# Cross-attention and product-key experts: one head a tile built as an outer sum on GpSimd, and new instruction orders

### Which function is being tuned?

```python
x = x + attention(layernorm(x), ctx_1024)         # 16 heads of 8, 64 context rows
h = layernorm(x); x_norm = rms(h) * norm_w
q = (x_norm @ wq).reshape(B, T, 8, 2, 128)
sim = einsum('bthpd,hkpd->pbthk', q, keys)        # 8 routing heads, 2 sides, 32 keys
s1, i1 = top_k(sim[0], 16); s2, i2 = top_k(sim[1], 16)
final_scores, pk = top_k(s1[..., :, None] + s2[..., None, :], 16)   # of 32 x 32 pairs
hidden = gelu(x_norm @ expert_down[final_idx]) * relu(final_scores)
x = x + hidden @ expert_up[final_idx]             # summed over 8 heads x 16 experts
```

### What does the change do?

Head 7 of each tile no longer goes through `pair`, `find_below` and `lower`: GpSimd forms its 1024 sums from the similarities (`outer`), VectorE zeroes those under the cut (`mask`) while GpSimd waits (`resume`), and `add_kept` goes on from there. ScalarE keeps heads 4, 5 and 6 of every tile, 12 in all where it kept 11, and VectorE adds 16 where it took 21. The keys are folded with their 32 columns as weights, four matmuls to a bank's partitions, then copied and turned. The first MAX8 of a head looks at 21 candidates, and the margin goes into the cut. Rounding of `spread` moves from ScalarE to GpSimd, `gelu` runs in halves with its table fetched ahead, context and keys' weights come in one load on ScalarE's queue, the filler matmuls fall from 22 to 13, and the bank places and the orders of all engines are new.

```diff
+FEW = [(0, 1, 0, 8), (1, 3, 0, 4), (4, 4, 0, 1)]
+FEWER = sum(ni * nj for _, ni, _, nj in FEW)
...
-ACT_HEADS = ((1, 4, 6), (1, 4, 6), (1, 4, 6), (1, 4))
-DVE_HEADS = tuple(tuple(h for h in range(RH) if h not in a) for a in ACT_HEADS)
-DVE_LAST = (3, 5, 2, 0)
...
+PAIRED = [7, 7, 7, 7]
+OUTER = [[7], [7], [7], [7]]
+ALONE = [[4], [4], [4], [4]]
+MORE = [[5, 6], [5, 6], [5, 6], [5, 6]]
+SUMMED = [[2, 3, 1, 0], [3, 0, 1, 2], [1, 3, 0, 2], [2, 1, 0, 3]]
+GATHERS = [2, 2, 2, 2]
...
 KEEP_WARM = {
-    ('attnT', 3): 2, ('kv', 0): 1, ('kv', 1): 3, ('norm', 2): 2, ('pairs', 0, 2): 1, ('pairs', 1, 6): 1,
-    ('pairs', 1, 7): 1, ('pairs', 2, 6): 1, ('probs', 0, 0): 1, ('q', 0): 1, ('q', 1): 1, ('scores', 0, 0): 1,
-    ('sims', 2): 1, ('simsT', 1, 0): 4, ('simsT', 1, 1): 1,
+    ("kv", 0): 3, ("q", 1): 2, ("q", 2): 2, ("scores", 1, 0): 3, ("y", 1): 3,
 }
...
+            def fold_keys(part):
                 if part == 0:
-                    claim("sim_w")
+                    claim("fold")
                     pe.wait_ge(routing_loaded, 32)
-                for h in (2 * part, 2 * part + 1):
-                    for s in range(2):
-                        at = (2 * h + s) * NK
-                        mm = pe.matmul(bank(PLACES["sim_w",])[:, at:at + NK], wqT[:, 2 * h + s, :], keysT[:, h, s, :],
-                                       start=True, stop=True)
-                if 2 * part + 2 == RH:
-                    give(mm, "sim_w")
+                ps = bank(PLACES["fold",])
+                for n in (2 * part, 2 * part + 1):
+                    for k in range(GROUP):
+                        h, s = (GROUP * n + k) // 2, (GROUP * n + k) % 2
+                        mm = pe.matmul(ps[k * NK:(k + 1) * NK, n * D:(n + 1) * D], keysT[:, h, s, :],
+                                       wqT[:, 2 * h + s, :], start=True, stop=True)
+                if part == 1:
+                    give(mm, "fold")
+            def turn_fold():
+                ps = claim("sim_w")
+                was_read("fold")
+                for n in range(HALF_CHUNKS):
+                    mm = pe.transpose(ps[:, n * P:(n + 1) * P], folded[:, n * D:(n + 1) * D], ident)
+                give(mm, "sim_w")
...
+            def gather(t, s, h):
...
+                if h == TOTAL:
+                    was_read("lowered", t, SUMMED[t][-1])
+                    src = kept_dve(t)
+                else:
+                    src = homes[t, h]
+                    if h in OUTER[t]:
+                        pe.wait_ge(masked[t, h], 1)
+                    elif h == ALONE[t][0] and MORE[t]:
+                        pe.wait_ge(kept_summed[t], len(MORE[t]))
+                    else:
+                        was_read("lowered", t, h)
...
+            warm_up(); project_kv(0); project_kv(1); turn_y(1); project_q(1); score(1); turn_y(0); turn_y(2)
+            turn_y(3); project_q(2); project_q(3); turn_scores(1, 0); score(2); fold_keys(0); turn_scores(1, 1)
+            attend(1, 0); score(3); fold_keys(1); project_q(0); turn_scores(2, 0); attend(1, 1); turn_scores(2, 1)
...
+            mix(3, 1); mix(2, 1)
...
             def load():
-                act.dma_start(for_q[:], for_q_in).then_inc(for_q_loaded, 16)
+                act.dma_start(for_kv[:], for_kv_in).then_inc(for_kv_loaded, 16)
+                act.dma_start(x_in[:, BATCH_TILES:, :], x_v[1]).then_inc(x_loaded[1], 16)
...
-                act.wait_ge(cut_ready[h // HALF_CHUNKS][t], h % HALF_CHUNKS + 1)
+                act.wait_ge(cut_ready[h // HALF_CHUNKS][t], 1)
                 nc.scalar.activation(below[:, p.bank // 2, :], p.ps[:], ACT.Relu, scale=-1.0,
-                                     bias=best[:, t, h, TOP - 1:TOP]).then_inc(below_ready[p.bank // 2], 1)
+                                     bias=cut[:, t, h:h + 1]).then_inc(below_ready[p.bank // 2], 1)
             def keep(t, h):
                 p = product(act, "lowered", t, h)
-                n = ACT_HEADS[t].index(h)
-                place_free(act, t, n)
-                nc.scalar.activation(kept_act(t, n), p.ps[:], ACT.Relu).then_inc(p.done, 1)
...
+            def root_in(b):
+                tiles = slice(b * BATCH_TILES, (b + 1) * BATCH_TILES)
+                pool.wait_ge(var_ready[b], 1)
+                nc.gpsimd.tensor_tensor(rstd[:, 0, tiles], var_eps[:, 0, tiles], neg_half[:],
+                                        ALU.pow).then_inc(rstd_ready[b], 1)
+            def root_attended(t):
+                pool.wait_ge(var2_ready[t], 1)
+                nc.gpsimd.tensor_tensor(rstd[:, 1, t:t + 1], var_eps[:, 1, t:t + 1], neg_half[:, 0:1],
+                                        ALU.pow).then_inc(rstd2_ready[t], 1)
+            def round_spread():
+                pool.wait_ge(spread_loaded, 16)
+                nc.gpsimd.tensor_copy(spread[:], spread_f[:]).then_inc(spread_ready, 1)
...
+            def add_rects(dst, rects, t, hs):
+                at = 0
+                n = RH // 2
+                for i0, ni, j0, nj in rects:
+                    a = sorted8[:, t, hs, 0, i0:i0 + ni].unsqueeze(3).to_broadcast([P, n, ni, nj])
+                    b = sorted8[:, t, hs, 1, j0:j0 + nj].unsqueeze(2).to_broadcast([P, n, ni, nj])
+                    ins = nc.gpsimd.tensor_tensor(dst[:, :, at:at + ni * nj].rearrange("p h (i j) -> p h i j", i=ni),
+                                                  a, b, ALU.add)
+                    at += ni * nj
+                return ins
+            def pair_few(t, q):
+                hs = slice(RH // 2 * q, RH // 2 * (q + 1))
+                pool.wait_ge(lists_sorted[q][t], 1)
+                add_rects(few[:, t, hs, :], FEW, t, hs).then_inc(few_ready[q][t], 1)
...
+            def outer(t, h):
+                pool.wait_ge(sims_ready[t], 1)
+                shape = [P, NK, NK]
+                nc.gpsimd.tensor_tensor(homes[t, h].rearrange("p (i j) -> p i j", i=NK),
+                                        sims[:, t, h, 0, :].unsqueeze(2).to_broadcast(shape),
+                                        sims[:, t, h, 1, :].unsqueeze(1).to_broadcast(shape),
+                                        ALU.add).then_inc(outer_ready[t, h], 1)
+            def resume(t, h):
+                pool.wait_ge(masked[t, h], 1)
+            def add_more(t, h):
+                n = MORE[t].index(h)
+                if n == 0:
+                    was_drained(pool, "lowered", t, ALONE[t][0])
                 else:
-                    pool.wait_ge(kept_summed[t], n - 1)
-                was_drained(pool, "lowered", t, ACT_HEADS[t][n])
-                total = kept_act(t, 0)
-                nc.gpsimd.tensor_tensor(total, total, kept_act(t, n), ALU.add).then_inc(kept_summed[t], 1)
+                    pool.wait_ge(kept_summed[t], n)
+                was_drained(pool, "lowered", t, h)
+                total = homes[t, ALONE[t][0]]
+                nc.gpsimd.tensor_tensor(total, total, homes[t, h], ALU.add).then_inc(kept_summed[t], 1)
...
+            root_in(0); set_up(); root_in(1); add_bias(2); add_bias(3); add_bias(0); round_spread(); add_bias(1)
+            root_attended(1); root_attended(2); outer(1, 7); pair_few(1, 1); split(1); root_attended(0); split(2)
+            pair_cands(1, 1); root_attended(3); pair_few(2, 0); pair_few(1, 0); split(0); pair_few(2, 1)
+            pair_cands(1, 0); split(3); pair_few(0, 1); pair_cands(2, 1); pair_few(0, 0); pair_few(3, 0)
+            pair_few(3, 1); resume(1, 7); pair_cands(0, 1); pair_cands(0, 0); pair_cands(3, 0); outer(2, 7)
+            pair_cands(3, 1); outer(0, 7); resume(2, 7); resume(0, 7); add_more(1, 5); add_more(1, 6)
+            pair_cands(2, 0); outer(3, 7); add_more(0, 5); resume(3, 7); add_more(0, 6); add_more(3, 5)
+            add_more(3, 6); add_more(2, 5); add_more(2, 6)
...
+            def find_first(t, q):
+                dve.wait_ge(few_ready[q][t], 1)
+                for h in range(RH // 2 * q, RH // 2 * (q + 1)):
+                    reached[t, h] = step(nc.vector.max(best[:, t, h, :], few[:, t, h, :]))
+            def find_rest(t, q):
                 heads = range(RH // 2 * q, RH // 2 * (q + 1))
+                hs = slice(heads.start, heads.stop)
                 dve.wait_ge(cands_ready[q][t], 1)
                 for h in heads:
-                    reached[t, h] = step(nc.vector.max(best[:, t, h, 0:MAX8], cands[:, t, h, :]))
-                for h in heads:
                     dve.wait_ge(dve_step, reached[t, h])
-                    reached[t, h] = step(nc.vector.match_replace(cands_rest[:, h, :], best[:, t, h, 0:MAX8],
+                    reached[t, h] = step(nc.vector.match_replace(cands_rest[:, h, :], best[:, t, h, :],
                                                                  cands[:, t, h, :], 0.0))
                 for h in heads:
                     dve.wait_ge(dve_step, reached[t, h])
-                    nc.vector.max(best[:, t, h, MAX8:TOP], cands_rest[:, h, :]).then_inc(cut_ready[q][t], 1)
```

(143 more changed lines are left out.)

262 lines of the change are left out of this document (118 added, 144 removed), and 3 rows, old and new, of the table PLACES.

### What did one profiled run look like?

The page is one execution under the profiler, slowest core; times in us unless marked ns, Lnnn a source line. Parts: engine busy times, 40 slices in busy tenths (PEclk is TensorE's granted clock), DMA queues, the critical chain, the costliest instruction groups (busy, mean ns, idle before and its releaser), DMA issues.

```text
span 102.7 us, 1939 instructions; the slowest of 8 cores (100.6 to 102.7 us)
## 1 busy us (share of the span) xinstructions
PE 94.4 (92%) x593; PEld 67.0 (65%) x593; DVE 76.8 (75%) x296; ACT 69.4 (68%) x98; POOL 48.0 (47%) x103
## 2 busy tenths in 40 slices
PE   5819999999999999889989999989999999999991
PEld 2116569899685976535434997739845677688990
DVE  1326499394789689989799999789599995892751
ACT  3105133725376689999998999999997479968000
POOL 1282400002269786889959859916991000026000
PEclk9995899999996699999999999999999999999999
DMA  1989990000000000000000000000000000000000
GB/s 58 227 213 305 293 330 30 6 0 0 0 0 3 6 0 3 0 3 0 0 0 3 6 0 0 26 0 0 0 0 6 0 0 9 20 0 6 0 26 26
DMA packets 2426, 4.13 MB, mean 40 GB/s; under 512 B 240, under 2 KB 1776, under 8 KB 2288
## 3 DMA queue, kind: packets, MB, share of 16 engines
q1 hardware_dynamic: 2128, 3.67, 12.5%
q10 hardware_dynamic: 288, 0.33, 1.1%
HBM read 3.74 MB, written 0.26 MB: 39 GB/s over the span
## 4 chain that ended last, share of the span: by engine, by line
PE 62%; ACT 16%; DVE 9%; DMA 5%; issue 4%; SPq 1%; DVEq 0%; ACTq 0%
PE psum L435 9%; PE psum L425 9%; ACT below L607 6%; PE psum L443 6%; PE psum L470 5%; DMA ctxT<-in_ctxT 5%; PE psum L415 5%; PE psum L370 5%; DVE scores L837 5%; PE psum L356 3%; PE psum L399 3%; PE psum L314 3%; PE psum L286 3%; PE psum L346 3%; ACT simsT L596 3%
## 5 line engine op out<-in xcount | busy, mean ns | idle before, releaser
L607 ACT ACTIVATE below<-psum,best 128x1024 bf16<-128x1024 f32 x32 | 34.7, 1135 | 3.0 <-PE psum L425 3.0
L837 DVE SCALAR_TENSOR_TENSOR scores<-psum,scores 128x1024 f32<-128x1024 f32 x17 | 20.6, 1221 | 5.5 <-PE psum L435 5.0
L425 PE MATMUL psum<-spread,simsT 128*128 128x512 f32 x64 | 23.4, 458 | 0.3 <-DVE scores L837 0.3
L435 PE MATMUL psum<-below,below_ident 128*128 128x512 bf16 x64 | 19.1, 383 | 1.0 <-ACT below L607 1.0
L711 POOL TENSOR_TENSOR probsT<-probsT,wqT 128x1024 f32<-128x1024 f32 x4 | 9.5, 2372 | 17.4 <-ACT probsT L614 17.4
L425 PEld LDWEIGHTS psum<-spread,simsT 128*128 128x128 f32 x64 | 10.9, 190 | 4.7 <-DVE scores L837 1.5
L657 POOL TENSOR_SCALAR var_eps<-mean_var 128x1 f32<-128x1 f32 x8 | 1.5, 190 | 21.0 <-DVE mean_var L733 20.6
L435 PEld LDWEIGHTS psum<-below,below_ident 128*128 128x128 bf16 x64 | 4.5, 98 | 8.3 <-ACT below L607 5.7
L566 ACT ACTIVATE probsT<-psum 128x512 f32<-128x512 f32 x8 | 4.8, 598 | 7.4 <-PE psum L356 7.3
L775 DVE TENSOR_REDUCE peak<-psum 128x8 f32<-128x512 f32 x8 | 5.4, 684 | 5.5 <-PE psum L346 5.5
L470 PEld LDWEIGHTS psum<-up,geluT 128*128 128x128 f32 x64 | 7.9, 192 | 0.9 <-DVE geluT L848 0.4
(11 more groups left out here) (85 smaller groups left out, 179.3 us busy)
## 6 DMA issues: line engine op xcount, KB each, us to landing
wqT<-in_wqT SPq DMA_DIRECT2D x1, 1024.0 KB, 9.0
spread_f<-in_spread SPq DMA_DIRECT2D x1, 512.0 KB, 10.3
downT<-in_downT SPq DMA_DIRECT2D x1, 512.0 KB, 10.1
up<-in_up SPq DMA_DIRECT2D x1, 512.0 KB, 10.6
x_in<-in_x SPq DMA_DIRECT2D x2, 128.0 KB, 4.4
keysT<-in_keysT SPq DMA_DIRECT2D x1, 256.0 KB, 6.2
out<-y_out SPq DMA_DIRECT2D x4, 64.0 KB, 1.5
for_out<-in_for_out ACTq DMA_DIRECT2D x1, 192.0 KB, 4.1
```

The lines of the kernel that those rows point to most:

```text
L425: mm = pe.matmul(ps[:, s * BANK:(s + 1) * BANK], simsT[:, t, h, :], spread[:, s * BANK:(s + 1) * BANK], start=True, stop=False, skip_group ...
L435: mm = pe.matmul(bank(b + s), below_ident[:], below[:, b // 2, s * BANK:(s + 1) * BANK], start=False, stop=True, skip_group_check=True)
L607: nc.scalar.activation(below[:, p.bank // 2, :], p.ps[:], ACT.Relu, scale=-1.0, bias=best[:, t, h, TOP - 1:TOP]).then_inc(below_ready[p.ba ...
L837: ins = nc.vector.scalar_tensor_tensor(total, p.ps[:], 0.0, total, ALU.max, ALU.add)
```

### How long did it take before?

| what | value |
|---|---|
| three timed runs, us | 104.0, 104.93, 104.82 (median 104.82) |
| profiled execution, span of the slowest core, us | 102.7 (its eight cores 100.6 to 102.7) |
| TensorE matmuls, busy us (share) | 94.4 (92%) |
| TensorE weight loads, busy us (share) | 67.0 (65%) |
| VectorE, busy us (share) | 76.8 (75%) |
| ScalarE, busy us (share) | 69.4 (68%) |
| GpSimd, busy us (share) | 48.0 (47%) |

### What did the forecast say?

The prediction took TensorE, ScalarE and VectorE as close to full, the first two alternating on the path. Savings of 3.4 + 1.0 + 0.5 = 4.9 us, less about 0.9 for new waits, gave 104.8 - 4.0 = 100.8 us, range 96.5 to 104.5.

### Faster or slower?

The kernel now needs 3.6% more time.

The changed kernel takes 108.4 us (median of five runs, 108.03 to 109.96) where the kernel before took 104.82 (104.0 to 105.12): ratio 1.036, 95% interval 1.028 to 1.044, slower. The ratios of this document leave out runs that the chip's slower state may have touched (here 108.19, 108.4 and 109.96), so they differ from those of the medians, which take in all runs.

The account below looks back on a forecast made before the run.

Parts of the forecast that it names:

- The start, which was to save 1 us: At the kernel's start, issuing the context's load on another queue, together with the weights, saves about 1 us.
- the nine fewer fillers: On TensorE, nine fillers less are at most 3.4 us; most sat in gaps, so about 0.5 us counted.
- The 3.4 us on the path from four `find_below` less: From 60 to 70 us TensorE and ScalarE alternate; the smaller saving, ScalarE's 3.4 us, counts on the path.
- The new waits, put at 0.9 us: Across the new orders of the engines, new waits take back about 0.9 us of the summed savings.
- the 4.9 us added up: Sum of expected savings: 3.4 us on the path, 1.0 at the start, 0.5 from fillers, before new waits.
- VectorE, taken as an even trade: VectorE does one operation of 1.2 us less; its shorter first search pays for its new small operations.
- The rival, GpSimd's pile of additions at the end with 106 us: GpSimd's last additions, behind mask waits, fall late and hold back banks: near 106 us; slower by over 1% 0.11.

### Why was the prediction wrong?

The main cause of the slowdown is the load of `for_out` (192 KB: output weights and the biases of V and O), which moved from second to third on ScalarE's queue, while VectorE's new order put work that needs it ahead of the norms of three tiles (of two before). Moving that one load back to an early place, with all else as in the changed kernel, gives 103.81 us for 108.4, a ratio to before of 0.989 (0.985 to 0.993). With GpSimd's wait for it left out (other loaded data in place of the bias) the kernel takes 104.2 us. Of the 7.6 us between the 100.8 predicted and the 108.4 measured, this load is 4.6; the other 3.0 are gain that did not come even with the load early, when the first `find_below` still started 3.7 us later than before (median of the eight cores).

- **The start, which was to save 1 us, was the step that failed.** The prediction looked only at the context, which came 7.2 us in, and expected 1 us from loading it with the weights on another queue. That part was right: the first projection of keys starts at 5.4 us for 7.3 (core 7 after, core 6 before), and with `for_out` early the first similarities start at 24.9 to 26.0 us, by the core, where they started at 26.0 to 27.8 before. But a queue that takes a load puts another one behind it. `for_out` landed 6.7 us after its issue on the best core and 9.7 on the worst, where it had been 4.1 to 5.4, and on core 7 VectorE waited 3.8 us for what GpSimd makes of it. The prediction read neither the issue order of that load nor who in VectorE's order needs it.
- **That wait cost twice.** TensorE stood idle, its granted clock fell from 1.00 to 0.52 from 12 to 16 us and 0.62 to 20 us, the level of 1.2 GHz for most of that time. A core whose load was 2.1 us later had its similarities 4.1 us later. This is what TensorE: Matmul & The Clock Gate of the Trainium skill, "What's actually happening", says of the two levels, 1.2 GHz after idling and 2.4 GHz when busy; the trace agrees, at 0.5 and 1.0. Eight fillers in the gap took the time from 108.4 only to 107.54 us: of the two cores with a late load in the profiled execution, they kept the clock on the one where it took 8.5 us and not on the one where it took 9.1. The prediction treated the nine fewer fillers as a gain of 0.5 us and gave the clock no term. With the wait gone, the clock was at 1.00 on all cores from 8 to 20 us with the same 13 fillers, so that their number was not the cause there. (In the kernel before, with 22, six of eight cores had 0.57 to 0.61 from 8 to 12 us.)
- **The 3.4 us on the path from four `find_below` less** came off the stage but not off the time. The work went away as priced: ScalarE's `find_below` fell from 34.7 to 30.6 us busy. On core 5 the stretch from the first to the last `find_below` fell from 56.4 to 51.6 us. But it begins at 39.1 us and not at 34.1, with the first similarities at 26 us in both, so the end is at 90.7 for 90.5. With the load early it is the same: the first one comes at 38.0 to 39.1 us on the eight cores, where it came at 34.1 to 36.3 before. The prediction took the start of this stage as given, and part of the shorter stretch may be work moved ahead of it. The new orders put two GELUs ahead of the first `find_below` on ScalarE and the sorts of two tiles, for one, ahead of the first cut on VectorE; on core 5 the first `find_below` waited for that cut. Which of these makes it late was not shown: moving GpSimd's first outer sum off its early place changed nothing (103.74 us for 103.81). That a later start makes a later end was shown: with two sorts moved behind the first cut, TensorE waited for a PSUM bank, the stretch started 4.1 us later and the kernel's span grew by 3.9 on the same core. In the other direction there is the spread of the cores alone: with the load early, the core that began this stage first (38.0 us) ended at 100.6 and the one that began it last (39.1) at 101.7. No order was tried that starts the stage earlier on all of them, so what holds the gain back is in part argued.
- **The new waits, put at 0.9 us, were mis-sized.** With the late load mended the kernel gains 1.0 us (ratio 0.989) and not 4, so that new orders and waits, the later start among them, took about 3.9 of the 4.9 us added up. They showed in the windows from 60 to 70 us: TensorE was busy 9.60 of 10 us before, and 8.35 after on a core without the long wait. With the load early every core still had a wait of 1.7 or 1.8 us of TensorE for VectorE's sums between 56 and 66 us, and on six of eight the clock was at 0.57 to 0.69 from 60 to 64 us. That fall cost nothing that can be seen: the stretch from the first to the last `find_below` was 51.4 to 51.6 us on the cores with it and without it.
- **VectorE, taken as an even trade** (one long operation less, several small ones more), missed by 2 us: its busy time rose from 76.8 to 78.9 us, of which the eight new `cut` operations on 4 elements are 3.4.
- **The rival, GpSimd's pile of additions at the end with 106 us,** named a time near the measured one for a reason that didn't occur, so that its time came near by luck: on core 5, without the long wait, its last addition ends at 93.6 us, before VectorE's last sum at 94.5. GpSimd did matter at the start, as the link between a load and VectorE.

### What carries over to other kernels?

When a change moves one load forward, list the loads that it pushes back, and for each the first instruction in every engine's fixed order that needs it, through helpers on other engines too. Work that needs a late load belongs behind all work that doesn't. Look at all cores: a load near its deadline lands in time on some and late on others, and the slowest core is the time. When work is taken off a saturated stage, compare when that stage starts as well as how long it is.

### What was not expected of the hardware?

In the kernel that masks only 32 columns, on core 4, a VectorE operation on 4 elements a partition took 0.23 us at its shortest and 1.92 at its longest. The longest ended where GpSimd's outer sum ended (66.36 + 1.92 = 68.28, 66.33 + 1.92 = 68.25):

```profile
66.33 1.92 POOL L736 TENSOR_TENSOR scores<-sims 128x1024 f32<-128x1024 f32 x1
66.36 1.92 DVE L903 TENSOR_SCALAR cut<-next_best,below_top 128x4 f32<-128x4 f32 x1
```

In the same core the next one, 0.85 us from 69.79, ended at 70.64, with GpSimd's addition of 2.36 us from 68.26 (70.62). SBUF — State Buffer of the Trainium skill, "SBUF: two separate sides", calls the port pair that the two engines share "an exclusive lock, not a bandwidth split", held for a whole instruction, where the VectorE operation runs in a 2-port mode or reads two inputs from SBUF; the trace agrees as far as the ends of the instructions go, and does not show the mode. The change let GpSimd wait during the masks, but the small `cut` operations met the same neighbour. The cost was not small here, as read from the traces: on the two cores where this pair of operations was stretched, the sum of VectorE behind them came late, TensorE waited 2.9 us where the other six waited 0.7 to 1.5, and they ended at 102.8 and 103.1 us where the others ended at 99.3 to 100.5.

In one execution the same 192 KB load from the same queue landed between 6.7 and 9.7 us after its issue on the eight cores. DMA: Bandwidth & Descriptors of the Trainium skill, "Issuing engines are not separate DMA queues", says that loads of different issuing engines interleave on the same DMA engines; the trace agrees as far as the DMA engines, with loads of both queues under way, were busy 0.84 of the time from 4 to 8 us on core 7 and 0.91 on core 5. Why the same load is later on some cores is not shown.
